# A gathering stage: the norm's scaling behind the next chunk's first slot, transposes and logits one slot later

**Profile.** One profiled execution on the slowest core, in us unless ns is written; L12 is line 12 of the kernel. 1 busy time (PEld: TensorE's weight loads), 2 busy tenths in 40 slices (PEclk: granted clock), 3 DMA queues, 4 the chain that ended last, 5 costly groups with the idle time before them and its releaser, 6 DMA issues. The chain is left out here.

```text
span 3819.8 us, 35587 instructions
## 1 busy us (share of the span) xinstructions
PE 2427.2 (64%) x13568; PEld 1869.6 (49%) x13568; DVE 2332.8 (61%) x2895; ACT 809.5 (21%) x1347; POOL 1692.2 (44%) x1499
## 2 busy tenths in 40 slices
PE   2868996980666889925566666686922455444541
PEld 2757995980233579912344444465312344334441
DVE  5982887120799678844466666673054666666656
ACT  1241553002233145400111111112100111111110
POOL 2000002000788511127777777741027777777730
PEclk7986998995889989957788888886965555555555
DMA  1000000005000011123333343331013333333321
GB/s 28 1 1 10 1 1 11 1 10 62 8 0 0 1 37 34 42 73 105 94 100 108 108 118 108 108 87 28 0 54 105 100 102 102 102 102 101 102 57 25
DMA packets 129052, 213.77 MB, mean 56 GB/s; under 512 B 47102, under 2 KB 83350, under 8 KB 128135
## 3 DMA queue, kind: packets, MB, share of 16 engines
q0 software_dynamic: 62208, 169.95, 15.4%
q1 hardware_dynamic: 66695, 41.81, 5.1%
HBM read 184.97 MB, written 26.69 MB: 55 GB/s over the span
## 5 line engine op out<-in xcount | busy, mean ns | idle before, releaser
L1918 POOL DMA_INDIRECT l3g_rows<-l_table,l_index x648 | 627.4, 968 | 196.8 <-issue 195.3
L1918 POOL DMA_INDIRECT l2f_rows<-l_table,l_index x648 | 624.9, 964 | 201.2 <-issue 192.5
L1968 PE MATMUL l2f_ps_sampled<-l2f_rows,ident 128*128 128x512 f32 (+1 forms) x1152 | 378.5, 486 | 218.2 <-DVE l2f_rows L1936 152.1
L1648 POOL TENSOR_TENSOR l1w_point<-l1w_hat_x,l1w_hat_a 128x1296 f32<-128x1296 f32 x100 | 291.6, 2952 | 350.7 <-ACT l1w_hat_x L1609 233.9
L1968 PEld LDWEIGHTS l2f_ps_sampled<-l2f_rows,ident 128*128 128x128 f32 x1152 | 199.9, 209 | 396.8 <-DVE l2f_rows L1936 224.6
L1693 PE MATMUL l1w_ps_acc<-l1w_part,ident 128*128 128x384 f32 x600 | 230.2, 527 | 206.6 <-DVE l1w_part L1668 206.6
L1942 DVE TENSOR_REDUCE l3g_sampled<-l3g_rows 128x576 f32<-128x2304 f32 x72 | 293.3, 4074 | 2.5
L1693 PEld LDWEIGHTS l1w_ps_acc<-l1w_part,ident 128*128 128x128 f32 x600 | 113.2, 201 | 323.5 <-DVE l1w_part L1668 234.8
L1936 DVE TENSOR_TENSOR l2f_rows<-l2f_rows,l2f_ps_near_weight 128x2304 f32<-128x2304 f32 x72 | 183.4, 2547 | 108.5 <-DMA l2f_rows<-l_table,l_index 108.5
L2215 PE MATMUL l3g_ps_turn<-ident,l3g_sampled 128*128 128x128 f32 (+1 forms) x360 | 93.0, 422 | 225.8 <-DVE l3g_sampled L1942 225.8
L2223 PE MATMUL l3g_ps_out<-l_taps_w,l3g_sampled_t 128*128 128x64 f32 (+1 forms) x720 | 182.2, 424 | 61.2 <-ACT l3g_sampled_t L2261 61.2
(11 more groups left out here) (533 smaller groups left out, 5142.7 us busy)
## 6 DMA issues: line engine op xcount, KB each, us to landing
l2f_rows<-l_table,l_index POOLq DMA_INDIRECT x648, 2.8
l3g_rows<-l_table,l_index POOLq DMA_INDIRECT x648
l_table<-l2x_xp SPq DMA_DIRECT2D x24, 320.0 KB
l_table<-late_xn SPq DMA_DIRECT2D x24, 320.0 KB
l1w_v_halo<-v_image SPq DMA_DIRECT2D x16, 320.0 KB
l_table<-l1f_next_zeros SPq DMA_DIRECT2D x4, 648.0 KB
load_x_channels<-in_x SPq DMA_DIRECT2D x4, 576.0 KB
v_image<-l1a_v SPq DMA_DIRECT2D x16, 144.0 KB
```

Of the source, the lines that this page charges most:

```text
L1648: pool.tensor_tensor(point[n % 2][:], hat_x[e][:], hat_a[(q * N + d) % 2][:], ALU.mult).then_inc(s["point"], 1)
L1918: pool.indirect_dma_start(out=self.rows[s % NBUF][:, k], out_offset=None, in_=self.table, in_offset=bass.IndirectOffsetOnAxis(ap=self.inde ...
L1968: mm = pe.matmul(out, self.ident[:], self.gather.rows[n][:, points, q * C:(q + 1) * C], start=(q == 0), stop=(q == CORNERS - 1))
```

**Old kernel.**

| what | value |
|---|---|
| time, median of 3 runs (lowest, highest) | 3822.52 us (3817.81, 3823.14) |
| profiled execution: its time, its span | 3821.71 us, 3819.8 us |
| busy: TensorE, VectorE, GpSimd, ScalarE | 2427.2, 2332.8, 1692.2, 809.5 us |
| granted TensorE clock, mean share of full | 0.756 |
| `l2f_rows` gathers, whole program | 648 DMAs, 624.9 us busy, 201.2 us idle ahead of them |

**Computes.**

```python
sampled = _bilinear_gather(xp, y, xc)          # 9 points, 4 corners each, 64 channels
out = jnp.einsum('bckhw,ck->bchw', sampled, dw_w.reshape(C, K * K))
x = x + out
...
xf = _ln_t(t).reshape(-1, Dd)                  # norm over the 64 channels
probs = jax.nn.softmax(xf @ gate_w + gate_b, axis=-1)
top2_vals, top2_idx = jax.lax.top_k(probs, 2)
...
h = jax.nn.gelu(xf @ w1 + bb1, approximate=False)
y = h @ w2 + bb2
return (acc + we[:, None] * y, None)           # t = t + the weighted sum over 8 experts
```

**Change tried.** GpSimd issues only the first slot of chunk i+2 ahead of `root(i + 1)`, and `root(1)` follows `root(0)` with no gather between. VectorE computes the norm's statistics where the whole norm stood; the scaling comes behind slot 0 and the split behind slot 1 of the loop over slots. The transposes move to k = 2 and 3, the logits to k = 4 to 6, the shift of the logits to k = 7, and ScalarE copies the first transposed half after eight instead of four activations.

```diff
--- before.py
+++ after.py
@@ -939,14 +939,10 @@
                 gather = sampling.gather
                 gather.open(pool)
                 gather.pool(pool, range(0, AHEAD * CH + 1))
-                for c in range(NORM_AHEAD):
-                    root(c)
-                gather.pool(pool, range(AHEAD * CH + 1, AHEAD * CH + NBUF - 1))
-                for i in range(sampled_chunks - 1):
-                    root(i + 1)
-                    gather.pool(pool, range((i + AHEAD) * CH + NBUF - 1, (i + AHEAD + 1) * CH + NBUF - 1))
-                root(sampled_chunks)
-                gather.pool(pool, range((NCH - 1) * CH + NBUF - 1, S))
+                root(0)
+                for i in range(1, sampled_chunks + 1):
+                    root(i)
+                    gather.pool(pool, range((i + AHEAD - 1) * CH + 1, min((i + AHEAD) * CH + 1, S)))
             else:
                 for c in range(NORM_AHEAD):
                     root(c)
@@ -1048,6 +1044,11 @@
                 after = dict(zip((0, 1, 2, 3, 5, 6), steps))
                 next_steps = points.vector(dve, i - 1) if points and i else ()
                 next_after = dict(zip((1, 4, 7), next_steps))
+                if sampling and not last_chunk:
+                    *stats, rescale, split_again = norm_steps(i + NORM_AHEAD, False)
+                    for step in stats:
+                        step()
+                    after = {0: rescale, 1: split_again}
                 for k in range(CH):
                     if sample:
 
@@ -1059,7 +1060,7 @@
                     weigh(k)
                     dve.wait_ge(s["y_read"], i * CH + k + 3)
                     last = dve.tensor_reduce(mixed[:, k], scaled[:, k % 2].rearrange("p e c -> p c e"), AX, ALU.add)
-                    if k == 6 and not last_chunk:
+                    if k == (7 if sampling else 6) and not last_chunk:
                         shift(i + 1)
                     if k in after:
                         after[k]()
@@ -1117,9 +1118,7 @@
                 if following and i:
                     dve.wait_ge(s["added"], 2 * i)
                     following.norm.centre(dve, i - 1)
-                if sampling and not last_chunk:
-                    norm(i + NORM_AHEAD, False)
-                elif following:
+                if following and last_chunk:
                     follow(i - 1)
                 combine(i, sample, last_chunk)
                 if not last_chunk:
@@ -1195,9 +1194,10 @@
                     mm = pe.matmul(ps_y[k % 2][:, e], hidden[:, e, k * P:(k + 1) * P], w2[:, e], start=False, stop=(e == E_N - 1))
                 mm.then_inc(s["y"], 1)
 
-            TURN_LATE = 2 if NT_BUF == 1 else 1
+            TURN_AT, TURN_LATE = (2, 3) if sampling else (1, 1)
             HIDDEN_AT = (range(0, 2), range(2, 4), range(4, 6), range(6, 8)) if points else (range(0, 3), range(3, 6), range(6, 8), ())
-            LOGITS_AT = {3: range(0, 2), 4: range(2, 4), 5: range(4, 6), 6: range(6, 8)}
+            LOGITS_AT = {4: range(0, 2), 5: range(2, 5), 6: range(5, 8)} if sampling else \
+                {3: range(0, 2), 4: range(2, 4), 5: range(4, 6), 6: range(6, 8)}
 
             def chunk(i, sample, last_chunk=False):
 
@@ -1216,7 +1216,7 @@
                             points.project(pe, 2 * (i - 2) + k // 3)
                     if last_chunk:
                         continue
-                    if k == 1:
+                    if k == TURN_AT:
                         pe.wait_ge(s["logits_read"], i + 1)
                         turn(i + 1, 0)
                     if k == TURN_LATE:
@@ -1274,7 +1274,7 @@
                     gelu(i, 1, e)
                     if points and i >= 2 and e == E_N // 2 - 2:
                         points.copy_turned(act, m)
-                    if e == E_N // 2 - 1:
+                    if e == (E_N if sampling else E_N // 2) - 1:
                         act.wait_ge(s["turned"], (i + 1) * 2 + 1)
                         turned(0)
                 act.wait_ge(s["turned"], (i + 1) * 2 + 2)
```

**Effect.** Run time went up by 2.0%.

The kernel after takes 3896.59 us (median of 4 runs, 3881.86 to 3907.5) against 3822.07 us before: ratio 1.0195, 95% interval 1.015 to 1.0239. The change costs 74.5 us in the median. The profiled execution after took 3907.19 us, with a span of 3905.3 us.

The account below looks back on a forecast made before the run. The prediction took GpSimd's queue of gathers and roots to set the stage's pace. Waits of 70 us at roots 2 to 7 and 16 us at root 1 sum to 86 us over about 3822 us: 3908 us, range 3884 to 3932.

Parts of the forecast that it names:

- VectorE's stall is slack: VectorE before the scaling: its 16.31 us wait for the root, 99.7 us over seven scalings, is worth nothing to hide.
- The wait at roots 2 to 7: GpSimd's queue: reaching the root 23.0 us sooner, it waits 11.6 us for each of six roots, 70 us.
- a margin of 13.4: Kernel before: the variance ends at 2372.48, the root began at 2385.85, 13.4 us later.
- The 2 us: Before the gate: later logits move the exponential, with its 1.28 us table load, behind the last slot; estimated 2 us more.
- Root 1: GpSimd at root 1, now directly behind root 0 where 23 us of gathers stood: estimated 16 us of waiting.
- Nothing shortens GpSimd's own work: GpSimd's gathers and roots: the change makes none of this work shorter, so no gain offsets the waits.
- A fixed tail after the last gather: End of the stage: it finishes a fixed time after the last gather, so the tail adds no difference.

**Why the prediction was right, and which of its terms were not.**

**Main cause.** The kernel was forecast slower, by 86 us to 3908 us, and became slower, by 74.5 us to 3896.59 us. The cause is the place of the root, the norm's power of -0.5, in GpSimd's queue. GpSimd computes one root for each chunk of eight slots, between the indirect DMAs that gather the slots (nine to a slot). While it waited 10.91 us for the variance that root 6 needs, it issued no gather; the first gather behind that root started 0.20 us after its end. The Trainium skill, PSUM — Partial Sum Buffer, Engine vs sequencer instructions, says that the queues of ScalarE, VectorE and GpSimd are strictly first in, first out; the trace agrees. With one slot of the next chunk ahead of it instead of three, GpSimd reached the root before VectorE had the variance, and stood still 18.01 us at root 1 and about 10.9 us at each of roots 2 to 7: 83.3 us in the engine that paces the stage. GpSimd's new order alone, in the kernel before, cost 60.8 us (3881.51 against 3820.74 us); the other moves of the change alone, with the old order, cost nothing (3808.77 us); and one more slot ahead of the root, in the kernel after, gave all of it back (3811.27 us). With no slot ahead of roots 2 to 7 the wait there was 22.2 us and the time 3948.33 us, in one run. That the two halves together cost 13.7 us more than the order alone is explained in part: between their two profiles 4.1 us lie in the gathering, where the later shift of the logits delays the variance, and 23 us in the two chunks behind the last gather, which also vary between runs of one kernel.

**VectorE's stall is slack: right at heart.** VectorE's 16.31 us stall ahead of the scaling was said to be worth nothing to hide. It vanished, and VectorE waited for rows instead: over the stage's 72 slots its wait ahead of the weighing of the rows grew from 108.5 to 365.7 us, which also takes in most of what it had waited for TensorE's sums (82.8 us before and 5.0 after, between 1880 and 2620 us). The direct test is the kernel after with two slots ahead of the root: the stall was as good as gone (4.3 us over nine scalings), and without the one wait of 6.39 us that was left GpSimd needed 648.8 us from root 0 to the last gather; with the old order and 71.7 us of the stall left it needed 649.4. But "nothing" was too little for the moved steps as such. With the steps moved and the old queue kept, the kernel was 0.35% faster (ratio 0.9965, 0.9954 to 0.9976), 12 us; 6.1 us of it show in that profile from root 0 to the last gather, where GpSimd waited less for row buffers to come free (4.0 us over the stage, before 7.7) and the mean gather DMA was 961 instead of 964 ns. The rest of the 12 us is not settled: the stretch ahead of root 0, where the kernels do not differ, alone took between 1877.6 and 1885.2 us in the seven profiles.

**The wait at roots 2 to 7: right in size, one part wrong.** It was put at 11.6 us from two slots of 11.5 us less a margin of 13.4, and 2 us for a later exponential and its table load; it was 10.9. The 2 us were the wrong part: the gate, which weighs the experts, found the exponential done. In the profile after, the shift of the logits ends at 2414.89 us and the gate begins at 2415.65, right behind the addition to X and without a stall. ScalarE had loaded the table 16 us earlier, and then stood idle for 15.06 us:

```profile
2398.64 1.28 ACT L1249 ACT_TABLE_LOAD   x1
2414.99 0.26 ACT L1249 ACTIVATE l2f_expo<-l2f_prob 128x64 f32<-128x64 f32 x1 [15.06 <-DVEq L1015]
```

Only the shift's own 0.8 us moved behind the last slot, which is the difference between the 10.9 us after and the 10.1 us with GpSimd's order alone.

**Root 1: right, slightly low.** For root 1, which now follows root 0 with no gather between, 16 us was the estimate and 18.01 us the wait. With one slot put between root 0 and root 1 it was 6.39 us, 11.6 less.

**"Nothing shortens GpSimd's own work": wrong by 10 us.** This step put at nothing what the change does to the gathers themselves. From root 0 to the last gather GpSimd needed 655.5 us without a wait at a root, and 645.3 us beside 83.3 us of waits (728.61 less 83.32). Over the stage its gathers' busy time fell from 624.9 to 618.7 us and the idle time ahead of them from 201.2 to 197.2. So 73 of the 83 us reached the last gather. Nearly all of the 6.2 us of busy time are a few long gathers: between root 0 and the last gather 21 took more than 1.03 us in the profile before, and all 21 ran beside VectorE's work on the norm; after, there were 10, as GpSimd now stands still during the statistics. What they took beyond 0.947 us each, about the time of the others, sums to 8.0 us before and 2.5 us after.

**"A fixed tail after the last gather": wrong.** From root 8 to root 10 the two chunks behind the last gather took 76.5 us in the profile before and 88.3 in that after, with the same instructions; in the other five profiles, of four variants and a repeat of the kernel after, 65.2 to 81.9. TensorE was granted 0.87, 0.64 or 0.50 of full speed in the first of the two chunks, which then lasted 37, 49 or 54 us. These are means over the chunk; within it stretches of 10 us stood at 1.00 (2.4 GHz) or 0.50 (1.2 GHz). The first chunk lasted 37 us in both profiles without the moved steps, and 37, 38, 49, 54 and 54 us in the five with them; whether those steps make the low clock more likely is open. The profiled pair differs by 85.5 us, nearly the forecast of 86, and that is luck: the 10 us that GpSimd saved were made up by 11.7 us that the tail took longer in that execution. Eight runs of the kernel after, in two sets of four, spread from 3881.86 to 3907.5 us, and the medians of the two sets show no more than 74.5 and 78.5 us.

**What to carry to other kernels.**

When a small operation sits in the queue of an engine that issues the transfers, its place in that queue is a bet on when its input arrives: count what is issued ahead of it (here 11.3 us a slot) against the time until the input is there (here 22.2 us from the chunk's last gather, the wait with no slot ahead), and keep the sum on the safe side. Two slots, 22.6 us, were just enough here. A stall of another engine that waits for that operation may be pure slack; moving the operation forward to shorten it can turn slack into waiting of the engine that sets the pace. If the consumer can be moved without moving the producer, do that alone: here that was worth 12 us, and the rest of the change cost 88 (3808.77 to 3896.59 us).

**What was not expected of the hardware.**

The same 321 matmuls behind the last gather (190 and 131 in two chunks) took TensorE 50.4 to 73.7 us and the two chunks 65 to 88 us, with a mean granted clock of 0.50 to 0.87 in the first chunk and 0.50 to 0.81 in the second. In the profile after, the clock was at half from the first matmul after an idle time of 5.60 us, at 2635.49 us, until about 2668 us; in the profile before it was back at full from 2571 us on, and at half again when the matmuls resumed at 2601.16 us, after 7.87 us of idling. The Trainium skill, TensorE: Matmul & The Clock Gate, Part 1, describes a clock gate that follows TensorE's activity and has two levels; these rows agree as to the levels, and no run here shows when it opens. Two kernels that differ by 10 us in such a stretch should not be told apart by one profile each.

A gather takes longer on GpSimd beside some of VectorE's work: 1.24 to 1.44 us beside the norm's centring, statistics, scaling and split in the profile before, where the others took about 0.95. The more of the norm falls into GpSimd's waiting, the lower the mean: 964 ns before, 955 after and 952 with no slot ahead of the root. Why they take longer is not shown.
